# Edge groups of five chunks in place of three, and an earlier start of x's statistics, in a graph-and-attention layer on one core

**Trace summary.** One profiled execution on the slowest core, in us unless ns is written; L12 is line 12 of the kernel. 1 busy time (PEld: TensorE's weight loads), 2 busy tenths in 40 slices (PEclk: granted clock), 3 DMA queues, 4 the chain that ended last, 5 costly groups with the idle time before them and its releaser, 6 DMA issues.

```text
span 1634.2 us, 37845 instructions
## 1 busy us (share of the span) xinstructions
PE 1477.7 (90%) x15270; PEld 901.0 (55%) x15270; DVE 1110.2 (68%) x1683; ACT 716.9 (44%) x927; POOL 410.6 (25%) x228
## 2 busy tenths in 40 slices
PE   2978889779999999899999989999999998599898
PEld 2756656334465565555455555545565565355565
DVE  6589964596688898644588867568898874555200
ACT  4340011322478788712276771228778782321000
POOL 2030020074021121361011126131221226485100
PEclk9965569779999999999999999999999998799999
DMA  4000030411000000020000001300000001401000
GB/s 120 1 1 1 1 70 1 150 46 60 1 2 2 2 2 2 2 77 33 1 2 3 2 2 52 89 14 21 2 2 2 2 3 52 114 26 52 13 25 25
DMA packets 11666, 44.21 MB, mean 27 GB/s; under 512 B 3577, under 2 KB 3937, under 8 KB 8324
## 3 DMA queue, kind: packets, MB, share of 16 engines
q1 hardware_dynamic: 10203, 39.47, 8.1%
q10 hardware_dynamic: 1308, 2.56, 0.6%
HBM read 34.35 MB, written 7.68 MB: 26 GB/s over the span
## 4 chain that ended last, share of the span: by engine, by line
PE 70%; DVE 15%; issue 8%; ACT 5%; DMA 1%; POOL 1%; DVEq 1%; SPq 0%; ACTq 0%; POOLq 0%
PE PS L701 17%; PE PS L734 8%; PE PS L808 7%; PE PS L825 7%; PE PS L716 5%; PE PS L747 4%; PE PS L884 4%; PE PS L685 4%; DVE arena L1444 3%; DVE arena L1321 3%; PE PS L888 3%; PE PS L886 3%; ACT arena L1094 2%; PE PS L810 2%; PE PS L661 2%
## 5 line engine op out<-in xcount | busy, mean ns | idle before, releaser
L701 PE MATMUL PS<-arena 128*128 128x512 f16 (+1 forms) x1728 | 314.9, 344 | 24.1 <-DVE arena L1411 11.5
L1444 DVE TENSOR_REDUCE arena<-PS 128x2 f32<-128x1024 f32 (+7 forms) x316 | 313.0, 997 | 32.9 <-PE PS L825 25.5
L1085 ACT ACTIVATE arena<-PS 128x1024 f32<-128x1024 f32 (+4 forms) x324 | 266.7, 823 | 113.1 <-PE PS L810 82.5
L551 POOL TENSOR_TENSOR arena<-arena 128x708 f16<-128x708 f32 (+9 forms) x81 | 136.4, 1684 | 677.3 <-ACT arena L1094 677.3
L1434 DVE TENSOR_TENSOR arena<-arena 128x708 f16<-128x708 f32 (+7 forms) x243 | 239.6, 986 | 61.6 <-ACT arena L1094 58.8
L1094 ACT ACTIVATE arena<-arena 128x1024 f16<-128x1024 f32 (+4 forms) x324 | 275.4, 851 | 0.0
L701 PEld LDWEIGHTS PS<-arena 128*128 x1728 | 170.1, 99 | 168.4 <-issue 33.8
L884 PEld LDWEIGHTS PS<-arena 128*128 128x128 f16 (+1 forms) x2040 | 183.3, 97 | 122.0 <-issue 90.5
L884 PE MATMUL PS<-arena 128*128 128x65 f16 (+1 forms) x2040 | 220.6, 195 | 24.9 <-DVE arena L1479 13.8
L808 PE MATMUL PS<-arena 64*128 64x354 f16 (+8 forms) x1944 | 218.4, 330 | 2.3 <-ACT arena L1102 2.1
L886 PE MATMUL PS<-arena 128*128 128x64 f16 (+1 forms) x2040 | 218.2, 192 | 0.0
(11 more groups left out here) (199 smaller groups left out, 1598.7 us busy)
## 6 DMA issues: line engine op xcount, KB each, us to landing
x_spill<-arena SPq DMA_DIRECT2D x2, 2240.0 KB
arena<-x_spill SPq DMA_DIRECT2D x2, 2240.0 KB
arena<-in_tm_w SPq DMA_DIRECT2D x4, 1024.0 KB, 4.9
arena<-in_up_w SPq DMA_DIRECT2D x4, 1024.0 KB, 4.8
arena<-in_dn_w SPq DMA_DIRECT2D x4, 1024.0 KB, 5.0
arena<-in_sp_w SPq DMA_DIRECT2D x3, 1024.0 KB, 5.0
arena<-in_cr_w SPq DMA_DIRECT2D x3, 1024.0 KB, 4.8
out<-arena SPq DMA_DIRECT2D x10, 250.0 KB
```

The costliest lines, as they stand in the source:

```text
L701: last = mm_(PS[:, b * ACC + s:b * ACC + e], w[:, k, ds(m * 128, 128)], v[:, k, s:e], start=(k == 0 and i == 0), stop=(k == KD - 1 and i = ...
L1085: a_(e32[u % 3][0:rows_, :, 0:e - s], PS[0:rows_, at:at + 1024].rearrange("p (h c) -> p h c", h=2)[:, :, 0:e - s], ACT.Exp).then_inc(S["ex ...
L1444: v.tensor_reduce(part_max[g % 2][0:rows_, :, t - CHUNKS[c][0], r], PS[0:rows_, at0:at0 + 1024].rearrange("p (h c) -> p h c", h=2)[:, :, 0 ...
```

**Starting point.**

| what | value |
| --- | --- |
| time, median of 3 runs | 1636.82 us |
| profiled execution, its own time | 1636.29 us |
| its span in the trace | 1634.2 us |
| PE busy in the span | 1477.7 us (90%) |
| DVE busy in the span | 1110.2 us (68%) |
| loop's matmuls (L685) | x660, 114.6 us busy, mean 339 ns |
| loop's keys (L1321, 125x150) | x330, 105.4 us busy, mean 376 ns |
| first key, in the trace | 84.96 us |
| mean granted clock of TensorE, whole run | 0.933 |

**Reference program.**

```python
# x: (1250, 512); 41250 edges (src, dst), sorted by dst; edge_attr: (41250, 3)
xn = layernorm(x)
w = sigmoid(edge_attr @ conf_w.T + conf_b)[:, 0]
deg = zeros(1250).at[src].add(1.0)
dis = where(deg > 0, rsqrt(deg), 0)
norm = dis[src] * dis[dst] * w
agg = zeros_like(xn).at[dst].add(xn[src] * norm[:, None])
x = x + agg @ lin_w.T + lin_b
x = x + ffn(layernorm(x))          # router, two attentions by experts, cross attention, MLP
```

**Change tried.** A group has five chunks and a window of 23 nodes (230 columns), so there are 66 groups in place of 110 and 66 windows to add. The ring of ten key tiles now holds two groups. A key no longer waits for its own slot of the ring; the wait in `add_window` of the group before stands for it. Ahead of the loop VectorE takes x's statistics before the bounds, the half one-hots and the logits; TensorE turns the first two tiles of x ahead of the first two parts of the degrees; ScalarE takes the sigmoid after the sixth tile. Some tiles lie elsewhere in SBUF.

```diff
-GC = 3
+GC = 5
 NG = EC // GC
-WIN = 15
+WIN = 23
 KW = WIN * NT
 NS = N + WIN
 RING = 10
...
             mm_(DEG, zeros[:, :], iota[:, 0:NT], start=True, stop=False)
+            x_turn(0)
+            x_turn(1)
+            pe.wait_ge(hi_ready, 1)
             degrees(0)
             degrees(1)
-            x_turn(0)
-            x_turn(1)
             pe.wait_ge(w_split, 1)
             for t in range(NT):
                 y_product(t)
                 if t + 2 < NT:
                     x_turn(t + 2)
+                if t + 2 < HOT_PARTS and t < 3:
                     degrees(t + 2)
+                if 4 <= t < HOT_PARTS - 1:
+                    degrees(t + 1)
...
             a_(WH[0], w_in, ACT.Copy, scale=WS).then_inc(lin_high, 1)
-            act.wait_ge(logit_ready, 1)
-            a_(ew, ew, ACT.Sigmoid, bias=confw[:, 3:4]).then_inc(ew_ready, 1)
...
+                if t == 5:
+                    act.wait_ge(logit_ready, 1)
+                    a_(ew, ew, ACT.Sigmoid, bias=confw[:, 3:4]).then_inc(ew_ready, 1)
...
             x_statistics(0)
+            bounds()
+            x_scales(0)
+            half_hots()
+            source_hots(v, 1)
+            x_low(0)
+            x_statistics(1)
+            x_low(1)
+            x_scales(1)
+            source_hots(v, 2)
+            x_low(2)
+            source_hots(v, 3)
             base_table()
-            x_scales(0)
-            source_hots(v, 2)
-            x_statistics(1)
-            x_low(0)
-            x_scales(1)
-            x_low(1)
-            source_hots(v, 3)
-            for t in range(2, NT):
+            x_low(3)
+            logits()
+            source_hots(v, 4)
+            for t in range(4, NT):
                 x_low(t)
-                if t + 2 < NT:
-                    source_hots(v, t + 2)
-                if t == 4:
-                    dve.wait_ge(ew_ready, 1)
...
+                if t + 1 < HOT_PARTS:
+                    source_hots(v, t + 1)
+                if t == 7:
+                    weights()
 
             dve.wait_ge(adj_zeroed, ZERO_DVE + 1)
             dve.wait_ge(table_ready, 1)
+            dve.wait_ge(hot_free, RING)
...
                 for g in range(NG):
                     for c in range(GC * g, GC * (g + 1)):
-                        dve.wait_ge(hot_free, e0 + (c + 1))
                         v.tensor_scalar(key_both[:, c % RING, :], iota[:, :], krel[:, c:c + 1], w_both[:, c:c + 1],
                                         ALU.is_equal, ALU.mult).then_inc(key_made, 1)
                     if g:
                         add_window(g - 1)
```

More of the change, by code:

```diff
@@ L114, in build @@
         hi_hot = view(EA + 7920, F16, EC, NT, parts=TP)
[L115 to L122, removed]
+        key_halves = view(EA + 14520, F16, RING, KW, 2, parts=TP)
+        key_both = view(EA + 14520, F32, RING, KW, parts=TP)
+        lo_twice = view(EA + 14520, F16, EC, 2, parts=TP)
+        hi_twice = view(EA + 15840, F16, EC, 2, parts=TP)
+        base_keys = view(R1 + 60544, F32, NG, parts=TP)
+        spans = view(R1 + 60816, F32, NG, parts=1)
         xs = view(WSL + UNIT, F32, NT, D, parts=TP)
@@ L178, in build @@
         zero_col = sb("zero_col", [TP, 1], F32)
+        bases_f = sb("bases_f", [1, NG], F32)[:, :]
+        bases_i = sb("bases_i", [1, NG], I32)[:, :]
         widest = sb("widest", [1, 2], F32)
@@ L635, in _ @@
             mm_(PS[0:1, 128:128 + NG], dmm[:, 1:2], ident[0:NG, 0:NG], start=True, stop=True).then_inc(bases_done, 1)
-            pe.wait_ge(hi_ready, 1)
             def degrees(part):
@@ L1186, in _, with bounds, half_hots, logits @@
             source_hots(v, 0)
[L1187 to L1199, removed]
+            def bounds():
+                dve.wait_ge(dstg_in, 16)
+                v.tensor_reduce(dmm[:, 0:1], dst_g, AX.X, ALU.min)
+                v.tensor_reduce(dmm[:, 1:2], dst_g, AX.X, ALU.max).then_inc(bounds_ready, 1)
+            def half_hots():
+                pairs_ = [TP, EC, NT // 2, 2]
+                v.tensor_tensor(hi_hot.rearrange("p c (a b) -> p c a b", b=2), hi_twice.unsqueeze(2).broadcast_to(pairs_),
+                                iota[:, 0:NT].rearrange("p (a b) -> p a b", b=2).unsqueeze(1).broadcast_to(pairs_),
+                                ALU.is_equal).then_inc(hi_ready, 1)
+            def logits():
+                dve.wait_ge(attr_in, 16)
+                dve.wait_ge(conf_in, 16)
+                link(v.tensor_scalar(ew, attr[:, 0, :], confw[:, 0:1], None, ALU.mult))
+                link(v.scalar_tensor_tensor(ew, attr[:, 1, :], confw[:, 1:2], ew, ALU.mult, ALU.add))
+                v.scalar_tensor_tensor(ew, attr[:, 2, :], confw[:, 2:3], ew, ALU.mult, ALU.add).then_inc(logit_ready, 1)
             def base_table():
@@ L1283, in _, with weights @@
             x_statistics(0)
-            base_table()
-            x_scales(0)
-            source_hots(v, 2)
-            x_statistics(1)
-            x_low(0)
-            x_scales(1)
-            x_low(1)
-            source_hots(v, 3)
-            for t in range(2, NT):
-                x_low(t)
-                if t + 2 < NT:
-                    source_hots(v, t + 2)
-                if t == 4:
-                    dve.wait_ge(ew_ready, 1)
-                    link(v.tensor_scalar(ew, ew, 0.0, ES, ALU.max, ALU.mult))
-                    link(v.tensor_copy(w_halves[:, :, 1], ew))
-                    link(v.tensor_tensor(w_halves[:, :, 0], ew, w_halves[:, :, 1], ALU.subtract))
+            bounds()
[9 more added lines that the diff above has]
+            source_hots(v, 3)
+            base_table()
+            x_low(3)
+            logits()
+            source_hots(v, 4)
+            def weights():
+                dve.wait_ge(ew_ready, 1)
+                link(v.tensor_scalar(ew, ew, 0.0, ES, ALU.max, ALU.mult))
+                link(v.tensor_copy(w_halves[:, :, 1], ew))
+                link(v.tensor_tensor(w_halves[:, :, 0], ew, w_halves[:, :, 1], ALU.subtract))
+            for t in range(4, NT):
+                x_low(t)
+                if t + 1 < HOT_PARTS:
+                    source_hots(v, t + 1)
+                if t == 7:
+                    weights()
             dve.wait_ge(adj_zeroed, ZERO_DVE + 1)
             dve.wait_ge(table_ready, 1)
+            dve.wait_ge(hot_free, RING)
             dve.sem_inc(added, 1)
```

**Estimate beforehand.** The prediction took VectorE as the loop's slower engine, with TensorE becoming the limit at the low clock after the change. It summed 1636.8 - 11.5 (start) - 6 (loop) to about 1619 us, range 1606 to 1632.

**Outcome.** The kernel now needs 0.84% less time.

The changed kernel takes 1622.8 us (median of 4 runs, 1619.45 to 1625.54) against 1636.35 us for the kernel before on the same chip: ratio 0.9916, 95% interval 0.9892 to 0.9940. That is 13.6 us less. The profiled execution has a span of 1623.8 us and a mean granted clock of 0.967 (before 0.933). At 1625.54 us it was the longest of the four; the two shortest took 1619.45 and 1620.52 us.

What follows compares the result with a forecast made beforehand.

Steps and rivals of the forecast that it cites:

- The start's 11.5 us: Ahead of the loop: taking x's statistics before the wait for the confidence weights was to save 11.5 us.
- The loop's 6 us: Loop over groups: 66 groups of five were likeliest to take 120 us against 126 us for 110 groups, 6 us less.
- x's arrival: Start: x's first half was estimated to land near 13 us, bringing the first product from 41.4 to about 28 us.
- degrees: Start, TensorE: its work in the stage was claimed to be the same as before.
- stalls: Start, behind the first product: VectorE's interleaved work of more than 30 us might hold TensorE up for some 2 us.
- the time of a group: Loop, VectorE: five keys with 80 more columns each, no waits, and an add of about 0.43 us: 1.70 to 1.93 us.
- what bound it before: Loop before the change: VectorE was taken as the slower engine, at 1.15 us a group, with TensorE at 1.2 GHz.
- The clock: Loop, TensorE: at half clock 2.0 us a group, 132 us in all, becoming the limit; clock expected to rise for part.
- The feared way to slower: Loop 143 us, 17 more, and late x data eating most of the start's gain: near 1645 us; slower by over 0.2%: 0.05.

**Why the total came close, and which steps were wrong.**

The main cause of the gain: with groups of three the loop was paced by VectorE's sequencer, which hands out the engine's instructions and does the waits, register loads and address arithmetic between them. The change lifted that limit. The kernel took 1635.5 us. With the keys' waits gone and one wait put ahead of the loop it took 1619.5 us, and with the waits kept and the register load of the window's base gone 1618.9 us. In both VectorE went from about 9.4 to 10.0 us busy in 10, while TensorE stayed at 1.2 GHz. The change lifts the limit twice, by groups of five and by the missing waits, and once is enough. With the new start and the waits kept, groups of five took 1624.5 us where groups of three took 1631.9. Taking the waits out as well gave 1622.8 us, in a range that overlaps.

- **The total.** The forecast was 1619 us, 17.5 us less than before, with a range of 1606 to 1632; 1622.8 us was measured, 13.6 us less. The start's 11.5 us were 3.6 us in a run of their own, and that step missed. The loop's 6 us were 6.9 us between the traces, and 9.1 us between the medians with the new start alone (1631.9) and with the whole change (1622.8). That the total came so close is in part luck: one term was too large, the other too small.
- **The start: x's arrival was guessed.** The prediction had x's first half land near 13 us, with no row for it; it landed at 18.1 us. The first product, expected at 28 us, came at 34.3 us: 7.05 us were won there, not 13.4.
- **The start: degrees.** The prediction said that TensorE's work in the stage stays the same. But the first two parts of the degrees, 66 products in 7.15 us, had run while TensorE had nothing else to do, and the change puts them ahead of the first product. Putting them back made the first product 5.8 us earlier and the time no shorter (1623.8 us): TensorE then waited 3.86 us for one-hots of VectorE, its next 12 products took 5.30 us in place of 2.78, and VectorE waited 3.97 us for TensorE after that.
- **The start: stalls.** 2 us of stalls were allowed for behind the first product. From there to the loop the changed kernel took 2.75 us longer than before. A pause of 0.75 us for one-hots at 50 us and the slow products behind it (4.47 us in place of 2.78, granted clock 0.83) make 2.4 of them. The clock's share was not in the prediction. With the same order of work but groups of three and no waits, the clock was 1.00 there, the products took 2.78 us and the loop began 2.5 us earlier; with groups of three and the waits kept it was 0.83 again. Why the clock fell in one and not in the other stays open.
- **The loop: the time of a group.** 1.70 to 1.93 us was forecast and 1.85 measured, but three terms were off. The missing waits were to give back 0.05 us a key, 0.25 us a group; with five chunks they gave nothing that can be measured: keys are 0.31 us apart with and without them. The 80 further columns cost 0.04 us a key, the low end of 0.04 to 0.08. From the add to the next key it is 0.31 us, not 0.43. The errors cancelled.
- **The loop: what bound it before.** "VectorE is the slower engine" was read from 9.34 us busy in 10. The missing 0.66 us was the sign: neither VectorE nor TensorE (8.83 us) was full. The rest of a group beside the keys was put down to the add, while 0.13 us of it was the add's late start: the sequencer, with its register load and address arithmetic behind it, reached the add only when the last key had already ended.
- **The clock.** It was forecast that TensorE at 1.2 GHz could not keep up with groups of five (2.0 us a group), would be busy throughout and so get 2.4 GHz for part of the loop. The clock did rise: between 106 and 108 us TensorE was busy for 2.00 of 2 us, and from 108 to 210 us the granted clock was 1.00. It did not make the gain: the fastest variants ran that loop at 1.2 GHz.
- **The feared way to slower.** Keys of 0.35 us and useless waits were to make the loop 17 us longer. The waits were indeed useless with five chunks, but the keys were 0.31 us apart. The 1645 us given for it does not follow from its own terms: 17 us more and most of the start's 11.5 us gone is 1648 us or more.

Last, the change's headline is worth less than its side effect. Without waits, three chunks need 1.02 us, 112 us for 110 groups, and five need 1.85 us, 122 us for 66: 330 keys with 0.04 us more each cost some 13 us, and 66 adds at 0.31 us in place of 110 at 0.22 save 4. With the new start and no waits, groups of three took 1614.7 us, 8.1 us less than the changed kernel. The loops of the two traces differ by 8.7 us.

**What to carry to other kernels.**

An engine at 93 to 95% busy in a steady loop, with no releaser named for most of its gaps, is worth a look at its sequencer's own rows: register loads, address arithmetic and waits on loop counters add up beside the engine's work, and what counts is the longer of the two sums per round, here 1.15 us against 1.02. Removing a met wait helps only while the sequencer is the longer one, so measure it apart from other edits. Before work is moved ahead of a wait, look up when its data lands and what the engine that feeds it must do in series.

**What the runs showed of the hardware that had not been expected.**

A register load with its address arithmetic holds VectorE's sequencer for 0.299 + 0.183 + 0.023 us, more than one key costs the engine (0.27 us), and a wait on a loop counter plus a constant brings an operation of 0.040 us. Taking out all of these waits was worth 16 us where the sequencer set the pace and nothing that can be measured where the engine did.

TensorE's products can run at half their later rate while the record of the granted clock says full speed. The changed kernel, timeline and stretch:

```profile
27.19 7.15 PE L641 MATMUL PS<-arena 125*125 125x10 f16 x66
34.19 5.30 PE L659 MATMUL PS<-arena 128*125 128x512 f16 x12
...
44.70 2.04 PE L641 MATMUL PS<-arena 125*125 125x10 f16 x33
46.60 2.78 PE L659 MATMUL PS<-arena 128*125 128x512 f16 x12
```

```profile
30.00:40.00 10.00, 10.00 (x62) 7.66 (x62) 6.77 (x19) 2.55 (x5) 0.00 (x0) 1.00 0.01 2
```

Twelve products took 5.30 us at a granted clock of 1.00 and 2.78 us ten microseconds later. TensorE had done nothing until 23.6 us. Later, at 52.51 us, twelve such products took 4.47 us, and there the record does show less than full speed (0.83).

While GpSimd subtracts its ten tiles (91.20 to 104.42 us in the changed kernel), keys take about three times as long: five of 230 columns took 4.85 us against 1.62 otherwise, and in the kernel before three of 150 columns took 2.50 us against 0.88. The add, which reads PSUM, is not slowed. No run moved GpSimd's work away, so that it is the cause is only argued. The changed kernel, VectorE:

```profile
91.67 4.85 DVE L1340 TENSOR_SCALAR arena<-iota,arena 125x230 f32<-125x230 f16 x5
96.44 0.38 DVE L1334 SCALAR_TENSOR_TENSOR arena<-PS,arena 125x230 f32 x1
...
105.71 1.62 DVE L1340 TENSOR_SCALAR arena<-iota,arena 125x230 f32<-125x230 f16 x5
```
